# Vision transformer block: fp32 projections, value rows padded to 40, row maxima subtracted on TensorE

**Trace summary.** The page is one execution under the profiler, slowest core; times in us unless marked ns, Lnnn a source line. Parts: engine busy times, 40 slices in busy tenths (PEclk is TensorE's granted clock), DMA queues, the critical chain, the costliest instruction groups (busy, mean ns, idle before and its releaser), DMA issues.

```text
span 106.7 us, 2196 instructions
## 1 busy us (share of the span) xinstructions
PE 85.5 (80%) x776; PEld 71.3 (67%) x776; DVE 83.2 (78%) x201; ACT 54.9 (51%) x138; POOL 24.1 (23%) x37
## 2 busy tenths in 40 slices
PE   0099999958576459998979899879695999999980
PEld 0028999947354347876877677657462999999970
DVE  3958995488989998899999999995657689728441
ACT  4628623158884442434765426275826998624310
POOL 7600029930004909401700804000000000000000
PEclk9999999999999965599999999999999999999999
DMA  1999920000000592721000101000000000001103
GB/s 48 284 339 393 377 82 0 6 0 0 0 18 21 117 403 80 233 99 31 19 17 26 24 14 26 21 15 23 11 9 0 0 0 0 6 0 49 49 0 129
DMA packets 5162, 7.93 MB, mean 74 GB/s; under 512 B 2689, under 2 KB 3577, under 8 KB 5152
## 3 DMA queue, kind: packets, MB, share of 16 engines
q1 hardware_dynamic: 4720, 5.44, 15.4%
q0 software_dynamic: 432, 2.36, 6.5%
HBM read 6.42 MB, written 0.61 MB: 66 GB/s over the span
## 4 chain that ended last, share of the span: by engine, by line
PE 58%; DVE 26%; issue 8%; ACT 5%; DVEq 0%
PE ps L703 45%; DVE v_rep L489 3%; DVE part_b L577 3%; PE ps L737 3%; PE ps L863 2%; DVE xw_in L641 2%; DVE top L637 2%; PE ps L757 2%; PE ps L841 2%; PE ps L827 2%; ACT square L418 2%; PE ps L875 1%; DVE stats L519 1%; PE ps L795 1%; DVE part_a L572 1%
## 5 line engine op out<-in xcount | busy, mean ns | idle before, releaser
L270 POOL TENSOR_TENSOR k_heads<-kT,mask 128x592 f32<-128x592 f32 x7 | 8.2, 1180 | 9.6 <-DVE kT L617 9.5
L456 ACT COPY xw_in<-ps 111x306 f32<-111x306 f32 x16 | 5.9, 420 | 5.6 <-PE ps L841 5.5
L863 PEld LDWEIGHTS ps<-v_rep,xw_in 111*64 111x64 f32 (+1 forms) x192 | 6.2, 125 | 3.8 <-ACT xw_in L456 2.5
L863 PE MATMUL ps<-v_rep,xw_in 111*64 111x54 f32 (+1 forms) x192 | 6.9, 216 | 2.0 <-issue 0.9
L703 PE MATMUL ps<-xw_hi,xw_lo 128*128 128x256 f32 (+1 forms) x30 | 8.5, 302 | 0.0
L703 PE MATMUL ps<-xw_lo,xw_hi 128*128 128x256 f32 (+1 forms) x30 | 8.5, 301 | 0.0
L757 PE MATMUL ps<-ident,xw_in 128*128 128x128 f32 (+1 forms) x20 | 4.0, 285 | 5.5 <-DVE lnT_lo L549 3.2
L262 POOL TENSOR_TENSOR part_a<-part_a,part_b 128x512 f32<-128x512 f32 (+1 forms) x3 | 3.8, 1276 | 19.6 <-DVE part_b L577 19.6
L703 PE MATMUL ps<-lnT_hi,wg 128*128 128x296 f32 x24 | 7.1, 310 | 1.2 <-DVE lnT_lo L549 1.2
L496 DVE TENSOR_TENSOR xw_lo<-xw_in,xw_hi 128x848 fp32r<-128x848 f32 x6 | 6.2, 1042 | 1.9 <-ACT xw_hi L375 1.8
L660 DVE TENSOR_TENSOR xw_lo<-xw_in,xw_hi 128x296 fp32r<-128x296 f32 x12 | 5.4, 464 | 2.7 <-ACT xw_hi L463 2.7
(11 more groups left out here) (109 smaller groups left out, 258.5 us busy)
## 6 DMA issues: line engine op xcount, KB each, us to landing
xw_in<-in_xwT SPq DMA_DIRECT2D x6, 424.0 KB, 6.4
wg<-in_wgT POOLq DMA_DIRECT2D x1, 768.0 KB, 4.9
wu<-in_wuT POOLq DMA_DIRECT2D x1, 768.0 KB, 6.2
wd<-in_wdT POOLq DMA_DIRECT2D x1, 768.0 KB, 4.9
v_rep<-v_tok SPq DMA_DIRECT2D x36, 15.6 KB
wqk_in<-in_wqkT SPq DMA_DIRECT2D x1, 512.0 KB, 7.8
out<-h SPq DMA_DIRECT2D x4, 128.0 KB, 1.7
wv_in<-in_wvT SPq DMA_DIRECT2D x1, 256.0 KB, 6.1
```

The costliest lines, as they stand in the source:

```text
L270: engine.tensor_tensor(out=k_heads[:, p % K_RING], in0=kT[:, :, None, 2 * p * TOK:2 * (p + 1) * TOK].broadcast_to([P, KD, HALF_HEADS, 2 * ...
L456: nc.scalar.copy(probT[0:REP * TOK, p % 2, 3 * i:3 * i + 3, :], ps[0:REP * TOK, PT_BANK + i, 0:3 * ROWS].rearrange("p (g n) -> p g n", g=3 ...
L863: m = nc.tensor.matmul(ps[q, MIX_BANK, cols], probT[0:REP * TOK, p % 2, g, q], v, start=True, stop=True)
```

**Old kernel.**

| | before |
|---|---|
| median of 3 runs | 109.11 us (109.09 to 110.02) |
| profiled execution | 108.52 us, span 106.7 us |
| PE busy | 85.5 us (80%) |
| DVE busy | 83.2 us (78%) |
| ACT busy | 54.9 us (51%) |
| POOL busy | 24.1 us (23%) |
| chain that ended last | PE 58%, DVE 26%, issue 8%, ACT 5% |
| mean granted TensorE clock | 0.966 |

**Computes.**

```python
h = tok(x)                              # (16, 37, 256): patches @ W.T + b, class token, positions
q, k, v = layernorm(h) @ w_qkv.T        # 16 heads of 16
q, k = rope(layernorm_head(q) * q_gamma + q_beta), rope(layernorm_head(k) * k_gamma + k_beta)
attn = softmax(q * 16 ** -0.5 @ k.T) @ v
h = h + attn @ w_proj.T + b_proj
g = layernorm(h)
h = h + (silu(g @ wg.T) * (g @ wu.T)) @ wd.T   # 768 hidden units, integer weights / 127
```

**Change tried.**

- The q/k and v projections multiply fp32 operands directly (two products of 128-row chunks each) in place of six fp32r products of halves; the halves of wqk, wv and of the first normalised tiles are no longer made. The centring of wqk stays.
- VectorE takes the row maxima only. TensorE adds minus the maxima onto the scores in PSUM (a new step, shift, with a negative identity as the weights), and ScalarE takes the exponential from PSUM. The next pair's scores wait for that exponential; before, they waited for the subtraction.
- The values of a head are spread in 40 rows in place of 37, and the probabilities have three zero columns more for each head; in PSUM a head's scores take 38 columns.
- GpSimd clears all spread values; VectorE fills the constant tile first. Ten products of it run in place of six, all ahead of the embedding.
- The lists of PE, ACT, DVE and POOL are new (that of PE is shown).

```diff
-FIRST_RINGS = 2
+
+
+VROW = TOK + 3
+WTOK = TOK + 1
...
 PE_ORDER = _order("""
-embed0 embed1 embed2 embed3 norm0 embed4 norm1 qk0 v0 norm2 qk1 rope0 norm3 qk2 v1 norm4 rope1 score0 qk3
-v2 score1 probT0 qk4 rope2 mix0 score2 v3 probT1 attnT0 v4 score3 mix1 rope3 probT2 score4 mix2 probT3
-attnT1 mix3 attnT2 proj0 score5 rope4 attnT3 probT4 proj1 mix4 score6 probT5 attnT4 mix5 score7 attnT5
-probT6 proj2 mix6 probT7 renorm0 attnT6 mix7 proj3 attnT7 renorm1 proj4 renorm2 ffn0 ffn1 ffn2 renorm3
-ffn3 ffn4 renorm4 ffn5 ffn6 ffn7 ffn8 down0 ffn9 ffn10 down1 step0 ffn11 step1 step2 step3 step4 step5""")
+embed0 embed1 embed2 embed3 norm0 qk0 v0 norm1 embed4 qk1 norm2 v1 norm3 rope0 qk2 v2 score0 qk3 rope1
+shift0 norm4 v3 probT0 score1 qk4 shift1 rope2 mix0 score2 probT1 v4 shift2 attnT0 mix1 probT2 score3
+attnT1 mix2 shift3 proj0 score4 probT3 rope3 attnT2 shift4 mix3 rope4 probT4 score5 attnT3 mix4 shift5
+proj1 score6 probT5 attnT4 shift6 renorm0 mix5 probT6 score7 attnT5 mix6 shift7 proj2 probT7 attnT6
+renorm1 mix7 proj3 attnT7 renorm2 proj4 ffn0 ffn1 renorm3 ffn2 ffn3 renorm4 ffn4 ffn5 ffn6 ffn7 ffn8
+down0 down1 ffn9 step0 ffn10 step1 ffn11 step2 step3 step4 step5""")
...
-WARM = 6
+WARM = 10
...
             sp.wait_ge(ones_made, 3)
             for p in range(PAIRS):
-                if p == FIRST_RINGS:
-                    sp.wait_ge(rings_made, 1)
-                sp.wait_ge(v_kept, 2 * tile_for(2 * (p + 1) * TOK))
+                sp.wait_ge(v_kept, 2 * tile_for((2 * p + 1) * TOK + VROW))
                 for b, t, r, lo, hi in spreads(p):
-                    k = r * TOK + lo - b * TOK
+                    k = r * VROW + lo - b * TOK
                     sp.dma_start(v_rep[k:k + hi - lo, p, b % 2, r, :, :],
...
+            pool.wait_ge(ident_made, 2)
+            nc.gpsimd.tensor_scalar(minus_ident[:], ident[:], -1.0, None, ALU.mult).then_inc(minus_made, 1)
...
-            nc.gpsimd.memset(v_rep[:, 0:FIRST_RINGS], 0.0).then_inc(ones_made, 1)
             nc.gpsimd.memset(v_tok[:, :, :, :, 0:HD], 0.0).then_inc(ones_made, 1)
             nc.gpsimd.memset(v_tok[:, :, :, :, HD:HV], 1.0).then_inc(ones_made, 1)
-
-            pool.wait_ge(wv_hi_made, 1)
-            nc.gpsimd.tensor_tensor(out=wv_lo[:], in0=wv_in[:], in1=wv_hi[:].bitcast(f32),
-                                    op=ALU.subtract).then_inc(wv_split, 1)
+            nc.gpsimd.memset(v_rep[:], 0.0).then_inc(ones_made, 1)
+
+
+            pool.wait_ge(patch_lo, KP)
+            probs = prob.rearrange("p u (h k) -> p (u h) k", k=VROW)
+            nc.gpsimd.memset(probs[:, :, TOK:VROW], 0.0).then_inc(pads_made, 1)
...
-            act.wait_ge(wv_loaded, 16)
-            nc.scalar.copy(wv_hi[:], wv_in[:]).then_inc(wv_hi_made, 1)
-
-            def wqk_upper(_):
-                act.wait_ge(wqk_centred, 1)
-                nc.scalar.copy(wqk_hi[:], wqk_in[:]).then_inc(wqk_hi_made, 1)
...
+            def keep_lnT(t):
                 a, n = TILES[t]
-                act.wait_ge(lnT_in, which * NT + t + 1)
+                act.wait_ge(lnT_in, t + 1)
+                nc.scalar.activation(lnT[:, :, a:a + n],
+                                     ps[:, NORM_BANK[0], 0:KD * n].rearrange("p (c n) -> p c n", c=KD),
+                                     ACT.Copy, scale=-1.0).then_inc(lnT_kept, 1)
...
             def exponentials(p):
                 act.wait_ge(shifted, p + 1)
+                if p == 0:
+                    act.wait_ge(pads_made, 1)
                 if p >= 2:
                     act.wait_ge(probT_in, 2 * (p - 1))
-                nc.scalar.activation(prob[0:ROWS, p % 2, :], logit[0:ROWS].rearrange("p h k -> p (h k)"),
-                                     ACT.Exp).then_inc(prob_made, 1)
+                s = ps[0:ROWS, SCORE_BANK:SCORE_BANK + KD, 0:CH * WTOK].rearrange("p c (h k) -> p c h k", k=WTOK)
+                nc.scalar.activation(prob[0:ROWS, p % 2, :].rearrange("p (c h k) -> p c h k", c=KD, k=VROW)[:, :, :, 0:TOK],
+                                     s[:, :, :, 0:TOK], ACT.Exp).then_inc(prob_made, 1)
...
-            nc.vector.memset(v_rep[:, FIRST_RINGS:PAIRS], 0.0).then_inc(rings_made, 1)
             nc.vector.memset(warm[:], 1.0).then_inc(warm_made, 1)
...
-            def wqk_lower(_):
-                dve.wait_ge(wqk_hi_made, 1)
-                nc.vector.tensor_tensor(out=wqk_lo[:], in0=wqk_in[:], in1=wqk_hi[:].bitcast(f32),
-                                        op=ALU.subtract).then_inc(wqk_split, 1)
...
             def take_top(p):
                 dve.wait_ge(scored, p + 1)
-                s = ps[0:ROWS, SCORE_BANK:SCORE_BANK + KD, 0:CH * TOK].rearrange("p c (h k) -> p c h k", k=TOK)
+                s = ps[0:ROWS, SCORE_BANK:SCORE_BANK + KD, 0:CH * WTOK].rearrange("p c (h k) -> p c h k", k=WTOK)[:, :, :, 0:TOK]
                 tops = top[0:ROWS, p % 2, :].rearrange("p (c h) -> p c h", c=KD)
                 nc.vector.tensor_reduce(tops, s, AX.X, ALU.max).then_inc(topped, 1)
-                dve.wait_ge(topped, p + 1)
-                if p >= 1:
-                    dve.wait_ge(prob_made, p)
-                nc.vector.tensor_tensor(out=logit[0:ROWS].rearrange("p (c h) k -> p c h k", c=KD), in0=s,
-                                        in1=tops[:, :, :, None].broadcast_to([ROWS, KD, CH, TOK]),
-                                        op=ALU.subtract).then_inc(shifted, 1)
...
             def project_qk(t):
                 a, n = TILES[t]
-                pe.wait_ge(lnT_split, t + 1)
+                pe.wait_ge(lnT_kept, t + 1)
                 if t == 0:
-                    pe.wait_ge(wqk_split, 1)
+                    pe.wait_ge(wqk_centred, 1)
                 else:
                     pe.wait_ge(parts_made, 3 * t)
                 split_product(ps[0:n, QK_BANK, :],
-                              [(lhs[w][:, c, a:a + n], [wqk_hi, wqk_lo, wqk_hi][w][:, c, :]) for w, c in both]
+                              [(lnT[:, c, a:a + n], wqk_in[:, c, :]) for c in range(KD)]
                               ).then_inc(qk_in, 1)
             def project_v(t):
                 a, n = TILES[t]
-                pe.wait_ge(lnT_split, t + 1)
+                pe.wait_ge(lnT_kept, t + 1)
                 if t == 0:
-                    pe.wait_ge(wv_split, 1)
+                    pe.wait_ge(wv_loaded, 16)
                 else:
                     pe.wait_ge(v_kept, 2 * t)
                 if ahead("rope", ("v", t)):
                     pe.wait_ge(k_ready, ahead("rope", ("v", t)))
                 split_product(ps[0:n, VT_BANK, 0:DIM],
-                              [(lhs[w][:, c, a:a + n], [wv_hi, wv_lo, wv_hi][w][:, c, :]) for w, c in both]
+                              [(lnT[:, c, a:a + n], wv_in[:, c, :]) for c in range(KD)]
...
-                    pe.wait_ge(shifted, p)
+                    pe.wait_ge(prob_made, p)
                 for c in range(KD):
                     for j in range(2):
                         a = (2 * p + j) * TOK
                         for r in range(2):
                             rows = slice(r * ROWS_HALF, (r + 1) * ROWS_HALF)
-                            cols = slice(c * HALF_HEADS * TOK, (c + 1) * HALF_HEADS * TOK)
-                            m = nc.tensor.matmul(ps[64 * j:64 * j + WIDE[j], SCORE_BANK + r, cols],
+                            cols = slice(c * HALF_HEADS * WTOK, (c + 1) * HALF_HEADS * WTOK)
+                            dst = ps[64 * j:64 * j + WIDE[j], SCORE_BANK + r, cols].rearrange("p (h k) -> p h k", k=WTOK)
+                            m = nc.tensor.matmul(dst[:, :, 0:TOK],
                                                  qT[rows, c, a:a + WIDE[j]],
                                                  k_heads[rows, p % K_RING, c, :, j * TOK:(j + 1) * TOK],
-                                                 start=True, stop=True)
+                                                 start=c == 0, stop=True, skip_group_check=True)
                 m.then_inc(scored, 1)
+
+            def shift_scores(p):
+
+                pe.wait_ge(topped, p + 1)
+                if p == 0:
+                    pe.wait_ge(minus_made, 1)
+                for r in range(2):
+                    tops = top[0:ROWS, p % 2, r * CH:(r + 1) * CH]
+                    m = nc.tensor.matmul(ps[0:ROWS, SCORE_BANK + r, 0:CH * WTOK], minus_ident[0:ROWS, 0:ROWS],
+                                         tops[:, :, None].broadcast_to([ROWS, CH, WTOK]), start=False, stop=True,
+                                         skip_group_check=True)
+                m.then_inc(shifted, 1)
...
-                    a = GROUP_HEAD[g] * TOK
-                    m = nc.tensor.transpose(ps[0:REP * TOK, PT_BANK + g // 3, (g % 3) * ROWS:(g % 3 + 1) * ROWS],
-                                            prob[0:ROWS, p % 2, a:a + REP * TOK], ident[0:ROWS, 0:ROWS])
+                    a = GROUP_HEAD[g] * VROW
+                    m = nc.tensor.transpose(ps[0:REP * VROW, PT_BANK + g // 3, (g % 3) * ROWS:(g % 3 + 1) * ROWS],
```

(98 more changed lines are left out.)

25 lines of the change are left out of this document (4 added, 21 removed).

**Effect.** Run time went down by 7.5%.

The changed kernel takes 102.21 us (median of 4 runs, 100.94 to 103.29), the kernel before beside it 109.41 us. The ratio is 0.9255, 95% interval 0.9155 to 0.9355: 8.2 us faster by the ratio, 7.2 us by the medians. In a second series it took 102.48 us (101.30 to 104.51) beside 109.18 us. The changed kernel's quick time in the second series is 101.32 us, beside 109.12 us for the kernel before.

The account below looks back on a forecast made before the run. The prediction took TensorE and VectorE, both busy over 9 of 10 us in the attention stage, to share the limit. It summed 109.1 - 3.0 (start) - 1.0 (attention) = 105.1 us, between 101.8 and 108.4.

Parts of the forecast that it names:

- The start: Embedding, ahead of the attention: it begins near 6.8 us where it began at 8.2; gain 3.0 us, between 1.5 and 4.5.
- both marks: Embedding: its start near 6.8 us, and its matmuls' faster pace (0.28 us, not 0.41) coming earlier than about 14 us.
- The fp32 projections: Attention stage, TensorE: about 0.7 us more per tile for q and k, 0.4 us for v; 5.5 us for five tiles.
- The two parts: Start and attention stage: gains of 3.0 us and 1.0 us, each taken off 109.1 us.
- The maxima: Attention stage: eight subtractions of 0.78 us, 6.2 us, leave VectorE; TensorE gains about 0.3 us each, 2.4 us.
- the limit moved to TensorE: Attention stage: 8 us of VectorE work goes, 8 us of TensorE work comes, so TensorE becomes the limit.
- The half clock: Attention stage, granted clock 0.76: with TensorE's idle time it pays for most of the added work; gain there 1 us.
- the lists and the 40-row spread: Whole kernel: the 40-row spread and the feed-forward part change nothing that counts; no separate size given for the lists.
- The way to slower: Attention stage: TensorE already full, its 8 us of added work comes out whole, start returns 3 us: 113 us; slower 0.08.

**Why the kernel got faster, and where the prediction was wrong.**

The direction was right and the size was not: 105.1 us were forecast, 4 us of gain, and 102.2 us measured, a gain of 7.2 us by the medians and 8.2 us by the ratio.

The main cause is that two chains through VectorE were cut. Its clearing of the spread values no longer delays the start, which is worth 4.2 us: with the old start put back (and six constant products in place of ten) the changed kernel took 105.49 us, where its quick executions on the same chip took 101.32. The clearing and the number of constant products were put back together, never apart. And fp32 projections need no lower halves from VectorE, which is worth about 4 us: with the fp32r halves put back as well the kernel took 109.65 us, on a chip on which the kernel before took 108.18. When five VectorE instructions of the halves' size were added to the fp32 kernel and awaited by TensorE, it took 109.27 us; with the same five awaited by nobody, 106.16 us on the same chip. So it is the wait that costs most, 3.1 us, and not VectorE's time.

**The start: mechanism right, size too small.** The prediction took 3.0 us for an embedding that begins at 6.8 us. It began at 5.83 us, since the constant products began at 1.45 us and not near 2.2, and above all the fast pace was there from 6.60 us (matmuls of 0.28 us) in place of 14.65 us; the first moments came 4.7 us earlier. The prediction had both marks in its rows and put no number on the second. TensorE starts at a slow pace and comes to the fast one after some work: in the kernel before, six constant products from 5.5 us were followed by matmuls 0.21 us apart up to 14 us and 0.12 us apart from there; with ten of them, begun at 1.45 us, the fast pace was there by 6.6 us in all four traces. The profile's granted clock reads 1.00 in both stretches, so it is the pace, near twice as slow, that points to the lower of TensorE's two levels (1.2 GHz, against 2.4 GHz). The Trainium skill, page "TensorE: Matmul & The Clock Gate", section "What's actually happening", says that the throttled state is the default and that activity releases it, and that the point varies from run to run; by that rule, the trace agrees: with the same six constant products the fast pace began at 8.5 us in one kernel and at 16.5 us in another. In the trace of the changed kernel with the old start it was the latest of seven (16.5 us), so how much of the 4.2 us hangs on where that point fell is not known.

**The fp32 projections: a price in the sum, the gain in the measurement.** This is the step that failed. The prediction charged them with 5.5 us of TensorE time, set the lower halves against that in half a sentence without a number, and so left a gain of 1 us for everything but the start. With the old start kept, the rest of the change measured 3.6 us (109.12 to 105.49; 3.2 us by the ratio). Both sides of the sum were wrong. The charge: the q/k products of a tile took 1.79 us from start to start against 1.50 us for the six of halves, and the busy time of the v products 1.09 us against about 0.95, so 0.4 to 0.5 us per tile and under 2.5 us in all. The estimate had doubled the 0.56 us of a product of half the width (which gives 2.24 us for two, not the 2.1 it wrote); at the full width a product took 0.90 us. The Trainium skill, page "FP8 and Floating Point Precision", section "TensorE Precision Notes", counts four passes for true fp32; two products make eight passes, and against six fp32r products, each taken as one pass, that is an estimate of 1.33, while the trace has 1.19. The credit: the halves stood between ScalarE's copy and every projection, in the in-order list of an engine that was 92% busy (9.21 of 10 us). TensorE waited up to 2.87 us for one in the kernel before, and at most 0.5 us for ScalarE's copy in the changed one. Work of 2.1 us in such a place was worth about 4 us.

**The two parts need each other.** The prediction added them as independent. The kernel before with the new start alone gave a ratio of 0.9956 (0.9889 to 1.0023), nothing: the first moments came at 19.02 us and not at 15.5, behind wqk's upper half (1.05 us, during which VectorE waited) and lower half (1.53 us) in VectorE's list. In its profiled execution TensorE then idled 5.10 us, and its clock was at half for the six microseconds after. In the kernel before, the long embedding had hidden those halves. The fp32 projections do away with them, and only then does an early embedding lead anywhere.

**The maxima: 6.2 us of VectorE work for 0.6 us.** The prediction set 2.4 us of TensorE time against the 6.2 us of eight subtractions taken off VectorE. With the subtraction back on VectorE the changed kernel took 101.81 and 102.10 us against 101.30 and 101.34. In that kernel TensorE waits for no subtraction, once for an exponential (0.7 us), and 2.9 us for the keys that VectorE keeps, against 0.3 us in the changed one; it has other work meanwhile. That this covers the step is read from the waits, and was not measured apart. That the limit moved to TensorE was right: it is busy 10.00 of 10 us from 40 to 50 us, where VectorE is busy 8.66.

**The half clock: no cost where it was measured.** The prediction let the removal of the slowed stretch (0.76 from 40 to 50 us) pay for part of the added work. It was not removed: in the changed kernel the granted clock is 0.50 from 38 to 40 us, just ahead of that window, and the low stretch is about half as long. Nor is it shown to have cost anything. When the kernel before was given products that filled the idle time ahead of it, its clock stayed at 1.00 from 36 to 48 us, and the last tile's projection began where it had begun (46.34 against 46.37 us): TensorE got there 1.56 us early and waited for VectorE. The time of the kernel did not change (ratio 1.0023, 0.9879 to 1.0167), but in the profiled execution the low clock came at other places, so what a full clock throughout would bring stays open.

**Right as forecast:** the lists and the 40-row spread alone give a ratio of 1.0022 (0.9943 to 1.0100), nothing. The way to slower, 113 us, did not come near.

What stays open: how much of the 3.1 us of the awaited instructions is the wait itself and how much the lower clock that follows the idle stretches it makes; and the size of the halves' cost more closely than to 2.7 us either way, since the kernels compared for it ran on different chips. And 1.8 us were given back behind the attention: TensorE arrives at the feed-forward part before ScalarE's 1.28 us table load is over and waits 1.44 us.

**What to carry to other kernels.**

Count what an operation costs by where it stands, not by its length: five instructions of 0.42 us between two engines, on a busy in-order list, cost nearly twice their length, while eight of 0.78 us on the same engine, for which TensorE did not wait, cost 0.6 us together. Before charging a wider format to TensorE, add up what its operands no longer need from the other engines. And when one part of a change shortens a stage, look at what that stage had been hiding; test the parts together as well as alone.

**What the runs showed of the hardware that was not expected.**

A clock at half speed can be free for a stretch: with the clock at 0.51 from 38 to 45 us in the kernel before, the last tile's projection began at 46.37 us, and with a full clock at 46.34, since VectorE set the pace. Behind a 5.10 us idle stretch in the kernel with the new start alone the granted clock was 0.50 through six busy microseconds, and the 1.2 us by which that kernel was ahead were gone after them.

Some small VectorE instructions were long in the stretches in which GpSimd issued its DMAs. In the timeline of the kernel after, an instruction on 128 x 32 values that takes 0.18 us elsewhere took 2.23 us:

```profile
31.85 0.76 POOL L358 DMA_DIRECT2D wg<-in_wgT  x1
...
32.28 2.23 DVE L589 TENSOR_TENSOR hnewton<-hguess 128x32 f32<-128x32 f32 x1
...
32.61 0.54 POOL L358 DMA_DIRECT2D wu<-in_wuT  x1
...
38.37 0.18 DVE L589 TENSOR_TENSOR hnewton<-hguess 128x32 f32<-128x32 f32 x1
38.38 0.59 POOL L358 DMA_DIRECT2D wd<-in_wdT  x1
38.59 1.65 DVE L591 SCALAR_TENSOR_TENSOR hnewton<-ssum,hnewton 128x32 f32<-128x32 f32 x1
```

Such a long instruction stands on the chain that ended last in both kernels (1.05 us before, 2.16 us after). In the changed kernel TensorE's longest idle stretch of the attention stage ends on an instruction that stands behind it in VectorE's list:

```profile
35.00 0.69 DVE L604 TENSOR_TENSOR qk<-part_a,hrstd 128x512 f32<-128x512 f32 x1
...
35.74 0.66 PE L789 MATMUL ps<-ident,qk 128*128 128x128 f32 x4 [1.88 <-DVE qk L604]
```

No run here looked for the cause of the long instructions: that it comes from GpSimd's DMAs is suggested by the times alone.
